# First two token tiles on two load queues, a shorter reciprocal root, 41 idle transposes, and the keys' low parts ahead of batch 1's roots

## The diff under test

Token tile 1 is loaded on ScalarE's queue rather than as second load on SyncE's. The root takes its seed in one operation (a factor of -0.5 on the bits) rather than two, and its second refinement has three operations rather than four: 9 dependent steps rather than 11. The identity is turned 41 times rather than 62. The first group of query products of batch 0 takes all four hi·hi before the four lo·hi, and waits for the two halves of the tokens' high parts at products 0 and 2 and for the weights' low part at product 4. In batch 0 the roots, the copies of moments (`keep_moments`) of batches 1 and 2 and the applied norm of batch 1 come behind both low parts of the keys on VectorE; only the statistics stay ahead. On ScalarE the high parts of the output weights (`weight_hi(3, j)`) come behind those of the keys.

```diff
-WARM_UP = 62
+WARM_UP = 41
-NORM_STEPS = 4 + 4 * REFINE
+NORM_STEPS = 10
...
         @block.sync
-            for t in range(ST):
-                sp.dma_start(xres[:, t, :], x_tiles[:, t, :]).then_inc(s_x0[t], 16)
+            sp.dma_start(xres[:, 0, :], x_tiles[:, 0, :]).then_inc(s_x0[0], 16)
...
         @block.scalar
+            eng.dma_start(xres[:, 1, :], x_tiles[:, 1, :]).then_inc(s_x0[1], 16)
             nc.scalar.preload_act_table(ACT.Exp)
...
                 if part.first:
                     context_keys_hi(b)
                     context_values_hi(b)
-                    for j in range(2):
-                        weight_hi(3, j)
...
                 key_hi(1)
-                if not part.first:
+                if part.first:
+                    for j in range(2):
+                        weight_hi(3, j)
+                else:
                     context_keys_hi(b)
...
             def rsqrt_of_variance(step, variance, y, width):
                 step(nc.vector.tensor_scalar(v, variance, EPS, None, ALU.add))
-                step(nc.vector.tensor_scalar(bits, v.bitcast(I32), 1, None, ALU.logical_shift_right))
-                step(nc.vector.tensor_scalar(y.bitcast(I32), bits, -1.0, RSQRT_SEED, ALU.mult, ALU.add))
-                for _ in range(REFINE):
-                    step(nc.vector.tensor_tensor(z, y, y, ALU.mult))
-                    step(nc.vector.scalar_tensor_tensor(out=z, in0=z, scalar=CUBIC, in1=v, op0=ALU.mult, op1=ALU.mult))
-                    step(nc.vector.scalar_tensor_tensor(out=w, in0=z, scalar=1.25 / CUBIC, in1=z, op0=ALU.subtract, op1=ALU.mult))
-                    step(nc.vector.scalar_tensor_tensor(out=y, in0=w, scalar=1.875, in1=y, op0=ALU.add, op1=ALU.mult))
+                step(nc.vector.tensor_scalar(y.bitcast(I32), v.bitcast(I32), -0.5, RSQRT_SEED, ALU.mult, ALU.add))
+                step(nc.vector.tensor_tensor(z, y, y, ALU.mult))
+                step(nc.vector.scalar_tensor_tensor(out=z, in0=z, scalar=CUBIC, in1=v, op0=ALU.mult, op1=ALU.mult))
+                step(nc.vector.scalar_tensor_tensor(out=w, in0=z, scalar=1.25 / CUBIC, in1=z, op0=ALU.subtract, op1=ALU.mult))
+                step(nc.vector.scalar_tensor_tensor(out=y, in0=w, scalar=1.875, in1=y, op0=ALU.add, op1=ALU.mult))
+                step(nc.vector.tensor_tensor(z, y, y, ALU.mult))
+                step(nc.vector.scalar_tensor_tensor(out=w, in0=z, scalar=-0.5, in1=v, op0=ALU.mult, op1=ALU.mult))
+                step(nc.vector.scalar_tensor_tensor(out=y, in0=w, scalar=1.5, in1=y, op0=ALU.add, op1=ALU.mult))
...
                 step(last)
+
+            def norm_rsqrt(t0, t1):
                 rsqrt_of_variance(step, mv[:, t0:t1, 1], rstd[:, t0:t1], t1 - t0)
...
                 if part.first:
                     dve.wait_ge(s_x1_in, 16)
                     norm_stats(ST, 3 * ST)
-                    keep_moments(ST, 3 * ST)
...
                 key_lo(1)
                 if part.first:
+                    norm_rsqrt(ST, 3 * ST)
+                    keep_moments(ST, 3 * ST)
                     norm_apply(1)
...
             norm_stats(0, ST)
+            norm_rsqrt(0, ST)
             norm_apply(0)
...
                     if arriving:
                         pairs = [(w[:, k], xnt_hi[:, k, :]) for k in range(DT) for w in w_e]
+                        if lands == 0:
+                            pairs = [(w[:, k], xnt_hi[:, k, :]) for w in w_e for k in range(DT)]
...
-                        if arriving and n in (0, 4):
+                        if lands == 0 and arriving and n in (0, 4):
+                            pe.wait_ge((s_w_hi, s_w_lo)[n // 4], 1)
+                        if lands == 0 and arriving and n in (0, 2):
+                            pe.wait_ge(s_xnt_hi, 1 + n // 2)
+                        if lands != 0 and arriving and n in (0, 4):
                             pe.wait_ge(s_xnt_hi, 2 * lands + 1 + n // 4)
...
-                    if part.first:
-                        pe.wait_ge(s_w_lo, j + 1)
+                    if part.first and j == 1:
+                        pe.wait_ge(s_w_lo, 2)
```

More of the change, by code:

```diff
@@ L47 @@
 RSQRT_SEED = float(0x5F3759DF)
-REFINE = 2
 CUBIC = 0.375 ** 0.5
-NORM_STEPS = 4 + 4 * REFINE
+NORM_STEPS = 10
 ROUTE_STEPS = (1, 5, 6)
@@ L165, in layer_program @@
         rstd = always("rstd", [P, NT], F32)
-        seed = always("seed", [P, NT], I32)
+        seed = always("seed", [P, NT], F32)
         scrap = always("scrap", [P, 1], F32)
@@ L1126, in rsqrt_of_variance @@
             def rsqrt_of_variance(step, variance, y, width):
-                v, z, bits = var_eps[:, 0:width], newton[:, 0:width], seed[:, 0:width]
-                w = bits.bitcast(F32)
+                v, z, w = var_eps[:, 0:width], newton[:, 0:width], seed[:, 0:width]
                 step(nc.vector.tensor_scalar(v, variance, EPS, None, ALU.add))
-                step(nc.vector.tensor_scalar(bits, v.bitcast(I32), 1, None, ALU.logical_shift_right))
-                step(nc.vector.tensor_scalar(y.bitcast(I32), bits, -1.0, RSQRT_SEED, ALU.mult, ALU.add))
-                for _ in range(REFINE):
-                    step(nc.vector.tensor_tensor(z, y, y, ALU.mult))
-                    step(nc.vector.scalar_tensor_tensor(out=z, in0=z, scalar=CUBIC, in1=v, op0=ALU.mult, op1=ALU.mult))
-                    step(nc.vector.scalar_tensor_tensor(out=w, in0=z, scalar=1.25 / CUBIC, in1=z, op0=ALU.subtract, op1=ALU.mult))
-                    step(nc.vector.scalar_tensor_tensor(out=y, in0=w, scalar=1.875, in1=y, op0=ALU.add, op1=ALU.mult))
+                step(nc.vector.tensor_scalar(y.bitcast(I32), v.bitcast(I32), -0.5, RSQRT_SEED, ALU.mult, ALU.add))
[6 more added lines that the diff above has]
+                step(nc.vector.scalar_tensor_tensor(out=y, in0=w, scalar=1.5, in1=y, op0=ALU.add, op1=ALU.mult))
             def norm_stats(t0, t1):
@@ L1409, in iteration @@
                     norm_stats(3 * ST, NT)
+                    norm_rsqrt(3 * ST, NT)
                     dve.wait_ge(s_moment_t, 1)
```

## The program it belongs to

```python
x = x + tanh(g_xattn[0]) * xattn(layernorm(x), ctx, wq, wk, wv, wo)   # keys and values: 256 cached + 256 new
x = x + tanh(g_ffn[0]) * ffn(layernorm(x), gate_w, mask_up, gate_proj, up_proj, down_proj, inv_map)

def layernorm(x): m, v = mean(x), var(x); return (x - m) / sqrt(v + 1e-5)
def xattn(x, k_cache, v_cache, ...):
    q, k_new, v_new = x @ wq.T, x @ wk.T, x @ wv.T
    k, v = concat(k_cache, k_new), concat(v_cache, v_new)
    return softmax(q @ k.T / sqrt(512)) @ v @ wo.T
def ffn(x, ...): # top 8 of 64 experts, weights summed and soft-maxed within 8 groups, SiLU-gated 352-wide inner layer
```

## Where the time went without the edit

| | us |
|---|---|
| time before, median of 3 (1050.33 to 1052.12) | 1050.77 |
| time of the profiled execution | 1049.79 |
| its span on the core | 1048.0 |
| TensorE (PE) busy | 1039.9, 99% |
| VectorE (DVE) busy | 753.6, 72% |
| ScalarE (ACT) busy | 391.1, 37% |
| GpSimd (POOL) busy | 621.9, 59% |
| TensorE in the chain that ended last | 91% |

### Profiler output for the unedited kernel

How to read it: one execution, slowest core, us unless ns; L and a number is a source line. 1 busy time by engine, 2 the same in 40 slices (tenths; PEclk the granted TensorE clock), 3 DMA queues, 4 the chain that set the end, 5 groups by cost and what they waited for, 6 DMA issues and landing times.

```text
span 1048.0 us, 14551 instructions
## 1 busy us (share of the span) xinstructions
PE 1039.9 (99%) x5382; PEld 888.4 (85%) x5382; DVE 753.6 (72%) x1331; ACT 391.1 (37%) x653; POOL 621.9 (59%) x547
## 2 busy tenths in 40 slices
PE   9999999999999999999999999999999999999998
PEld 9889988998988788888888878888888888888887
DVE  7875766687578798788789998766666566566565
ACT  5334324444434434243344424233333333333331
POOL 3012102223335987678789978768777777767661
PEclk9999999999999999999999999999999999999999
DMA  9233324457886305114232543692221120221202
GB/s 331 84 102 101 91 81 112 132 161 152 271 262 215 106 29 75 68 58 65 67 103 91 92 134 119 224 268 98 94 76 57 68 76 28 76 76 48 76 28 81
DMA packets 117431, 117.21 MB, mean 112 GB/s; under 512 B 21297, under 2 KB 98673, under 8 KB 117361
## 3 DMA queue, kind: packets, MB, share of 16 engines
q1 hardware_dynamic: 116928, 116.12, 38.0%
q10 hardware_dynamic: 432, 0.17, 0.1%
HBM read 84.58 MB, written 31.69 MB: 111 GB/s over the span
## 4 chain that ended last, share of the span: by engine, by line
PE 91%; DMA 2%; DVE 2%; POOL 1%; SPq 1%; ACT 1%; issue 0%; DVEq 0%; POOLq 0%; ACTq 0%
PE bank L1836 39%; PE bank L85 36%; PE bank L1639 7%; PE bank L1842 4%; PE bank L1850 2%; DMA x2l<-ot_lo 1%; POOL sums_lo L744 1%; DMA token_sums_l<-sums_lo 1%; PE bank L1658 1%; PE bank L1821 1%; SPq L497 1%; PE bank L1715 1%; DVE a_stack L1466 0%; SPq L491 0%; ACT probs L954 0%
## 5 line engine op out<-in xcount | busy, mean ns | idle before, releaser
L1836 PE MATMUL bank<-x2t,wgu_hi 128*128 128x512 f32 x1144 | 353.0, 390 | 0.0
L718 POOL TENSOR_TENSOR wgu_lo<-wgu_raw,wgu_hi 128x768 fp32r<-128x768 f32 (+2 forms) x143 | 221.3, 1555 | 83.2 <-ACT wgu_hi L881 80.8
L1836 PEld LDWEIGHTS bank<-x2t,wgu_hi 128*128 128x128 f32 x1144 | 214.8, 188 | 44.4
L1836 PE MATMUL bank<-x2t,wgu_lo 128*128 128x512 f32 x572 | 224.1, 392 | 0.8 <-DVE tmp L1533 0.8
L881 ACT CAST wgu_hi<-wgu_raw 128x512 fp32r<-128x512 f32 (+1 forms) x129 | 93.6, 727 | 222.2 <-PE bank L1842 185.4
L1482 DVE TENSOR_TENSOR xres<-xres,bank 128x512 f32<-128x512 f32 x175 | 119.8, 684 | 46.8 <-PE bank L85 46.0
L85 PE MATMUL bank<-wd_hi,at_second 128*128 128x512 f32 x336 | 130.7, 389 | 0.0
L1836 PEld LDWEIGHTS bank<-x2t,wgu_lo 128*128 128x128 f32 x572 | 107.5, 188 | 23.6 <-issue 1.6
L690 POOL TENSOR_TENSOR kt_lo<-ctxt_raw,kt_hi 128x256 fp32r<-128x256 f32 x32 | 24.6, 800 | 132.2 <-ACT kt_hi L889 132.2
L85 PE MATMUL bank<-wd_hi,at_first 128*128 128x512 f32 x256 | 99.8, 390 | 0.3 <-DVE xres L1482 0.3
L1475 DVE TENSOR_TENSOR tmp<-tmp,scalars 128x512 f32<-128x512 f32 x88 | 88.5, 1005 | 3.5 <-DMA scalars<-scals 0.6
(11 more groups left out here) (232 smaller groups left out, 2267.3 us busy)
## 6 DMA issues: line engine op xcount, KB each, us to landing
wgu_raw<-in_w_gate_up SPq DMA_DIRECT2D x43, 512.0 KB, 4.1
wd_raw<-in_w_down SPq DMA_DIRECT2D x22, 512.0 KB, 5.1
a_stacks<-a_stack SPq DMA_DIRECT2D x22, 192.0 KB, 1.9
a_stack<-a_stacks SPq DMA_DIRECT2D x22, 192.0 KB, 4.0
ctxt_raw<-in_ctx_t SPq DMA_DIRECT2D x8, 512.0 KB, 11.6
ctx_raw<-in_ctx SPq DMA_DIRECT2D x8, 512.0 KB, 7.6
x<-x_raw SPq DMA_DIRECT2D x8, 512.0 KB, 8.4
sums_raw<-x SPq DMA_DIRECT2D x16, 256.0 KB, 3.7
```

Of the source, the lines that this page charges most:

```text
L718: last = nc.gpsimd.tensor_tensor(wgu_lo[:, part], raw_of(quad)[:, part], f32(wgu_hi[:, part]), ALU.subtract)
L1836: last = nc.tensor.matmul(out_bank[:], stationary, moving, start=begins and n == 0, stop=n == len(pairs) - 1, skip_group_check=True)
```

## Expected

TensorE was taken to bound the kernel almost from its first transpose. About 2.0 us earlier projections and the 0.81 us gap made 2.8 us, less a new 0.4 us wait: 2.4 us saved, 1048.4 us predicted, between 1047.3 and 1049.8.

## Timing with the edit

Slower: a run takes 0.81% more time than it did.

The change made the kernel slower: 1059.32 us median of four runs (1057.83 to 1059.98) against 1050.55 for the kernel before in the same series, a ratio of 1.0081 with a 95% interval of 1.0063 to 1.0100. The profiled execution took 1057.83 us, with a span of 1056.0 us, 8.0 more than before. The prediction was 1048.4 us.

What follows compares the result with a forecast made beforehand.

Steps and rivals of the forecast that it cites:

- the rest follows TensorE: After batch 1's keys: all later work moves with TensorE, so the net 2.4 us gained at the start stays.
- 21 fewer give back at most 2.3 us: Kernel start: 21 fewer idle transposes, at 0.109 us each, free at most 2.3 us on TensorE.
- Then the tokens become the limit: Start, after the idle transposes: normalized tokens, ready near 8.0 us, set the projections' start, about 2.0 us earlier.
- The second queue saves about 0.3 us: Token loads at the start: tile 1 on another queue saves the 0.3 us for which the second tile was waited for.
- the root's two missing steps: Token norm on VectorE: two fewer of 11 dependent steps, about 0.2 us each, save 0.4 us.
- The gap ahead of batch 0's scores: TensorE's 0.81 us wait for the keys' low parts goes once the roots move behind them on VectorE.
- VectorE then limits batch 1's keys: TensorE arrives at 33.5 us, VectorE has the needed low part at 33.9, leaving a new 0.4 us wait.
- The way to the other side: Transposes and first projections at half clock for some 5 us, ending near 1053 us; slower by over 0.2% given 0.04.

## Review

### Why the prediction was wrong

The change cost 8.8 us (1059.32 against 1050.55 us) where 2.4 us less than the earlier median of 1050.77 was forecast. The reasoning on the first 40 us gave the right direction and most of the size, a lead of 1.9 us instead of 2.4; what followed from "the rest follows TensorE" did not hold.

**The main cause.** Taking 21 idle transposes out shortens TensorE's program by 42 instructions, and so shifts when the later 16 KB blocks of the program are loaded. One of them fell into the store of batch 4's turned tokens, made in batch 6: 2.4 us behind the issue of the low parts instead of 3.2 us ahead. That made the store late enough to be caught by the next one, 8 KB of scalars in 2048 packets of 4 bytes, after which the queues stand nearly still for some 8 us. The store landed after 13.1 us instead of 5.1, ScalarE could not reuse its buffer, and TensorE stood idle for 7.2 us. Four measurements carry this. The kernel before with nothing changed but 41 turns for 62 took 1058.22 us; in its trace everything lay 2.3 us later than before when it came to that store, so that a head start isn't what makes it slow. The whole change with 26 small transposes more, which keeps the program's length, took 1049.09. The whole change with 21 small transposes more took 1049.64 when they stood ahead of that store and 1053.54, with single runs from 1049.71 to 1062.11, when they stood behind it. And holding back the scalars' store until the tokens' had landed brought the whole change to 1050.74 with the block still in its bad place. In all ten traces the landing goes with the block: 5.0 to 5.7 us where it is loaded at least 2.1 us ahead of the issue, 13.1 to 14.4 where it is loaded 1.1 to 2.4 us behind and the scalars are not held back, and 7.6 where they are. That the block delays the store by occupying one of the transfer engines is an inference; the traces don't say which engine a packet used. The moved load isn't the cause: with it put back the whole change took 1057.19 us, and alone it took 1050.69.

**The size.** The start of the products behind the store came at 251.00 us instead of 246.00, though all had been 1.91 us early: 6.9 us. The idle time then brought TensorE to the lower clock, and the 36 products that followed took 10.62 us against 8.47 in the variant that kept the program's length: 2.2 us. The sum, 9.1 us, is what the events at 269 us show (from 1.91 early to 7.16 late). The span ended 8.0 us longer: a further 0.9 us, net, had gone by 373 us, in the first part of the feed-forward. TensorE waited there 0.24 us for a low part of weights (`wgu_lo`, at 335.5 us) and 0.72 us for `a_stack` (at 339.8). Both waits are in all six traces of kernels that hold the whole change, also where the store landed in time, and in none of the other four. So they come with the change and not with the store, and take back part of its gain; their cause is open. The Trainium skill's page "TensorE: Matmul & The Clock Gate", section "What's actually happening", gives 1.2 GHz as the clock of an idle array. This trace agrees: half the clock for about 6.8 us, from a point within the 7.2 us of idleness.

**Step by step.**

- "21 fewer give back at most 2.3 us", at 0.109 us each: mis-sized. The transposes took 8.37 us before and 7.02 after, so they gave back 1.35. The first turns come every 0.213 us and the later ones every 0.109. Those that the change leaves include all of the 0.213 us, and the fast pace set in later (at 6.5 us instead of 4.6). When it sets in differs from kernel to kernel: 41 turns took between 6.28 and 7.05 us in six kernels. In one window of 1 us the count is 7 where it had been 11, the kernel before first and then the one after:

```profile
4.60:5.60 1.00, 1.00 (x11) 1.00 (x10) 0.93 (x4) 0.00 (x0) 0.00 (x0) 1.00 0.99 337
```

```profile
4.60:5.60 1.00, 1.00 (x7) 1.00 (x6) 1.00 (x2) 0.20 (x1) 0.00 (x0) 1.00 0.93 304
```

  The granted clock of 1.00 in both rows doesn't speak against the clock as the reason. The view counts a time without a clock record as full, and the records begin only at 4.55 us in the trace before and at 6.48 us in the one after, just where the pace doubles, as from the lower level of the clock to the full one. Over the eight traces that have them they begin between 4.55 and 7.56 us. So the 1.35 us could as well have been 2.08, as with the load put back, where the fast pace set in at 5.01 us.
- "Then the tokens become the limit": not in the profiled execution. The transposes of the tokens followed the idle ones without a pause, and the projections started 1.35 us earlier, not 2.0.
- "The second queue saves about 0.3 us": wrong in sign. The first tile's statistics started at 4.35 us instead of 3.52 and those of both were done at 5.64 instead of 5.19; the tokens were normalized from 7.74 instead of 7.69, since the root's two missing steps (0.4 us) only made up for it. With the load alone put back they started at 7.45.
- The gap ahead of batch 0's scores (0.81 us) goes when the roots come behind the keys' low parts: it did, TensorE had no idle time there.
- VectorE then limits batch 1's keys, with 33.9 us for the low part that they need: right. That low part came from 33.40 to 34.1 and the keys at 34.13, after a wait of 0.3 us (0.4 was forecast); one of the two slow scalar steps stayed slow (1.21 us). The head start behind it was 1.9 us, against the 2.4 forecast.
- "The rest follows TensorE": this is the step that failed. It held for 200 us, in which nearly all work lay 1.9 us earlier than before, and then broke at one transfer, which took 13.1 us instead of 5.1. That store had been on the chain of waits of the kernel before already, with 3.8 us of waiting by ScalarE and 0.3 us of idle time on TensorE behind it, so that it had no slack; this was open to be read.
- The way to the other side that the prediction named, a clock that had not settled at the start, was there in a small form (1 us of the 2.3 hoped for from the turns) and wasn't the cause of the loss. With the 41 turns alone in the kernel before, the clock did fall early, to 0.57 from 30 to 34 us, after a wait of 2.78 us, and cost some of the 2.3 us by which that kernel was late.

### What to carry to other kernels

Taking out instructions isn't only taking out time: it moves every later block of that engine's program, and a block that lands in a transfer with no slack can cost more than the instructions did; so when a small change at one end of a kernel moves the time by many times its size, line up the issue times of both traces and look for the first event that leaves the constant shift. A store in 4-byte pieces was here a hazard for all that was still under way beside it: hold it behind the stores that something waits for, which brought this kernel from 1059.32 to 1050.74 us with the block still inside the store, or write it in larger pieces, which wasn't tried. To separate program length from timing, add small idle instructions on one side or the other of the suspect event, reckon with the time that they take themselves, and count the instructions in the trace, as one operation of the language can be two.

### What the runs showed of the hardware

- In batch 6 the store of 8 KB in 2048 packets of 4 bytes took 11.5 to 14.7 us to land, as long as 512 KB stores caught beside it. For about 7 us after its packets the queues moved under 80 GB/s in any microsecond, against 340 to 370 just before where transfers were under way, and 4 KB packets of a load took up to 5.5 us each. The Trainium skill's page "DMA: Bandwidth & Descriptors", section "Specifications", says that under 512 B a transfer engine does a read-modify-write; no run here shows whether that is why.
- With a 16 KB block of TensorE's program loaded inside it, and the 4-byte packets held back, a 512 KB store landed in 7.6 us instead of 5.0 to 5.7, although the block itself took 1.7 us.
- In the five traces in which the block came ahead of that store, one issue of SyncE just then came 1.1 to 2.2 us behind the last, where 0.6 to 0.7 is usual for these transfers, and 0.2 to 0.5 us after the block had ended (in the kernel before: block from 236.10 to 237.44, issues at 236.22 and 237.91 us). So a block seems to hold up the issuing of transfers too, and the store was then spared because it was issued behind it.
- With the block behind the issue the same program can come out fast or slow: ten runs of the kernel with the small turns in batch 7 lay between 1049.71 and 1062.11 us, while those with them in batch 4 lay within 1.7 us.
- Moving one of two first loads to a second queue brought nothing for the tile that was moved and delayed the other: with that change alone tile 1 landed at 4.44 us instead of 4.47 and tile 0 at 4.26 instead of 3.42, and the normalized tokens came at 8.14 instead of 7.69. SyncE issued the first load of weights 0.5 us earlier (1.18 instead of 1.65 us), and this landed at 6.29 instead of 7.26; that the weights took what the tokens lost is an inference.
